# Two attention layers as one software-pipelined loop, with two pairs of projection chunks made adjacent

### What does this kernel compute?

```python
h = h + _L0_attn_ref(_layernorm(h), ...)     # first attention, heads of 16 ("B")
h = h + _L0_ffn_ref(_layernorm(h), ...)      # second attention ("C")
h = h + _L1_attn_ref(_layernorm(h), ...)     # third attention ("D")
h = h + _L1_ffn_ref(_layernorm(h), ...)      # masked MLP ("F")

# second: q and k normalised over their 64 elements, output of each head gated
qkv = (x @ qkv_w + qkv_b).reshape(B, N, 3, H, HD)
q = _layernorm(q, q_norm_w, q_norm_b); k = _layernorm(k, k_norm_w, k_norm_b)
attn = softmax(einsum('bhqd,bhkd->bhqk', q * scale, k))
o = einsum('bhqk,bhkd->bhqd', attn, v)
o = (masked_gates[..., None] * o).reshape(B, N, H * HD)   # gates: softmaxes of x, top 2 of 10
return o @ proj_w + proj_b

# third: q and k divided by the square root of a norm taken across the heads
q = q * rsqrt(norm(q, axis=1, keepdims=True) + EPS)
k = k * rsqrt(norm(k, axis=1, keepdims=True) + EPS)
scores = softmax(einsum('bhid,bhjd->bhij', q, k) / scale[:, None, None])
return einsum('bhij,bhjd->bhid', scores, v) ... @ w_out.T + b_out
```

### What was edited?

One object now runs the second and third attention as a loop over 44 groups, of which 0 to 21 belong to the second and 22 to 43 to the third. What differs between the two (weights, gates, the copies of q) is chosen by the group. The third attention's norm of a group waits for that group's residual of the second instead of for a barrier. The loads for the MLP start when the 22nd output has been made. In the round, TensorE's chunk 2 moves up to stand behind chunk 1, ahead of the first turn of q and k and the last turn of the probabilities; chunk 5 moves up to stand behind chunk 4, ahead of the third turn of q and k. ScalarE copies chunk 5 right behind chunk 4, ahead of the copies of those turns.

```diff
-    phases = ("B", "C", "D")
+    phases = ("B", "D")
...
-        for _ in C.tensor(pe):
-            pass
-        phase_end(pe, "C")
-        for _ in D.tensor(pe):
+        for _ in CD.tensor(pe):
             pass
         phase_end(pe, "D")
...
-        phase_end(sp, "C")
+
+        sp.wait_ge(CD.s["O"], GROUPS)
         F.load(sp, ins)
...
+        self.n = GROUPS if small else 2 * GROUPS
+        self.third = self.n - GROUPS
...
+    def at(self, g):
+
+        return self.kind if self.kind == "B" else "C" if g < GROUPS else "D"
+
+    def nth_of(self, g, second, third, k):
+
+        return min(g, GROUPS) * second + max(g - GROUPS, 0) * third + k + 1 if g >= 0 else 0
...
         def norm_stats(g):
 
             k = g % 2
-            dve.bn_stats(b.stats[k][:, :], self.h[:, g, :]).then_inc(s["stats"], 1)
+            if g >= GROUPS:
+                after(dve, s["h"], nth(g - GROUPS, 1, 0))
+            dve.bn_stats(b.stats[k][:, :], self.h[:, g % GROUPS, :]).then_inc(s["stats"], 1)
...
-        if kind == "D":
-            scale_q(0, 2)
-            scale_q(0, 3)
...
             if chunks:
                 copy_chunk(g + 2, 4)
-            if kind == "C" and more:
+                copy_chunk(g + 2, 5)
+            if more and self.at(g + 1) == "C":
                 copy_qk(g + 1, 2)
-            if chunks:
-                copy_chunk(g + 2, 5)
-            if kind == "C" and more:
                 copy_qk(g + 1, 3)
             if chunks:
                 roots(g + 2, 0)
...
-        for g in range(GROUPS + 1):
-            this, before, more, chunks = g < GROUPS, g > 0, g + 1 < GROUPS, g + 2 < GROUPS
+        for g in range(self.n + 1):
+            this, before, more, chunks = g < self.n, g > 0, g + 1 < self.n, g + 2 < self.n
             if g + 3 < self.x_turns:
                 turn_x(g + 3)
...
             if chunks:
                 project(g + 2, 1)
+                project(g + 2, 2)
             if more:
                 turn_qk(g + 1, 0)
             if before:
                 turn_p(g - 1, 2)
-            if chunks:
-                project(g + 2, 2)
-            if before:
                 values(g - 1, 0)
             if chunks:
                 project(g + 2, 3)
...
             if chunks:
                 project(g + 2, 4)
+                project(g + 2, 5)
             if more:
                 turn_qk(g + 1, 2)
-            if chunks:
-                project(g + 2, 5)
             if before:
                 output(g - 1)
             if more:
                 turn_qk(g + 1, 3)
```

More of the change, by code:

```diff
@@ L136, in build_in @@
     pA = phase_tokenizer(nc, ctx, sem, Plan(region), Plan(shared.first_end), bank, h, ones, loaded)
-    B = Attention("B", shared, weights=wB, wout=oB, bias=None, image_of=image_of, row_of=row_of, loaded=loaded, **common)
-    C = Attention("C", shared, weights=splitC, wout=oC, bias=out_bias[:, 0, :], qk_affine=qk_affine, **common)
+    B = Attention("B", shared, weights=wB, wout={"B": oB}, bias=None, image_of=image_of, row_of=row_of, loaded=loaded, **common)
     F = FeedForward(nc, sem, Plan(region), Plan(shared.end), Plan(small_at), oD_at, bank, h, ident, ones, loaded, wD_at)
-    D = Attention("D", shared, weights=splitD, wout=oD, bias=out_bias[:, 1, :], head_scale=head_scale, tail=F, **common)
+    CD = Attention("CD", shared, weights={"C": splitC, "D": splitD}, wout={"C": oC, "D": oD},
+                   bias={"C": out_bias[:, 0, :], "D": out_bias[:, 1, :]}, qk_affine=qk_affine, head_scale=head_scale,
+                   tail=F, **common)
     stored = sem("stored")
@@ L196, in _ @@
         phase_end(act, "B")
[L197 to L200, removed]
+        for _ in CD.scalar(act):
             pass
@@ L214, in _ @@
         phase_end(dve, "B")
[L215 to L218, removed]
+        for _ in CD.vector(dve):
             pass
@@ L228, in _ @@
         phase_end(pool, "B")
-        C.gpsimd(pool)
-        phase_end(pool, "C")
-        D.gpsimd(pool)
+        CD.gpsimd(pool)
         phase_end(pool, "D")
@@ L597, in __init__ @@
         self.qk_uses = 2 if small else 4
-        self.qk_act = 4 if kind == "C" else 2
-        self.x_turns = GROUPS + 7 if tail else GROUPS
+        self.qk_act = 2 if small else 4
+        self.x_turns = self.n + 7 if tail else self.n
         self.turns = [("x", g, 0) for g in range(3)] + [("qk", 0, u) for u in range(self.qk_uses)]
-        for g in range(GROUPS + 1) if small else ():
-            before, more = g > 0, g + 1 < GROUPS
+        for g in range(self.n + 1) if small else ():
+            before, more = g > 0, g + 1 < self.n
             self.turns += [("qk", g + 1, 0)] if more else []
             self.turns += [("p", g - 1, 0)] if before else []
-            self.turns += [("x", g + 3, 0)] if g + 3 < GROUPS else []
+            self.turns += [("x", g + 3, 0)] if g + 3 < self.n else []
             self.turns += [("p", g - 1, 1)] if before else []
@@ L611, in __init__ @@
             self.turns += [("p", g - 1, 2)] if before else []
-        for g in range(GROUPS + 1) if not small else ():
-            before, more = g > 0, g + 1 < GROUPS
+        for g in range(self.n + 1) if not small else ():
+            before, more = g > 0, g + 1 < self.n
             self.turns += [("x", g + 3, 0)] if g + 3 < self.x_turns else []
@@ L618, in __init__ @@
             self.turns += [("qk", g + 1, u) for u in range(1, self.qk_uses)] if more else []
-        self.turns += [("x", n, 0) for n in range(GROUPS + 4, self.x_turns)]
+        self.turns += [("x", n, 0) for n in range(self.n + 4, self.x_turns)]
         self.vd = 32 if small else 64
@@ L641, in by_vector @@
     def by_vector(self, turn):
-        return turn[0] == "qk" and (self.kind == "D" and turn[2] >= 2 or self.kind == "B" and turn[2] == 0)
+        kind = self.at(turn[1])
+        return turn[0] == "qk" and (kind == "D" and turn[2] >= 2 or kind == "B" and turn[2] == 0)
     def banks_of(self, turn):
@@ L706, in norm_apply @@
             k = g % 2
-            x = self.h[:, g, :]
+            x = self.h[:, g % GROUPS, :]
             after(dve, s["rstd"], nth(g, 1, 0))
@@ L723, in split_hi @@
             dve.tensor_copy(b.xh[k][:, :, :], b.xt[g % 3][:, 0:2, :]).then_inc(s["xh"], 1)
-            if kind == "C":
+            if self.at(g) == "C":
                 dve.tensor_copy(b.xe[k][0:LO, :], b.xt[g % 3][0:LO, 1, :]).then_inc(s["xh"], 1)
@@ L741, in normalise @@
             v = b.raw[k][:, 768 * m:768 * m + 768].rearrange("p (a d) -> p a d", d=64)
-            if kind == "C":
-                after(dve, s["norm"], nth(g, 4, 2 * m + 1))
+            if self.at(g) == "C":
+                after(dve, s["norm"], self.nth_of(g, 4, 8, 2 * m + 1))
                 r = b.rn[k][:, 12 * m:12 * m + 12].unsqueeze(2).to_broadcast([GT, 12, 64])
             else:
-                after(dve, s["norm"], nth(g, 8, 4 * m + 3))
+                after(dve, s["norm"], self.nth_of(g, 4, 8, 4 * m + 3))
                 r = b.rn[k][:, 64 * m:64 * m + 64].unsqueeze(1).to_broadcast([GT, 12, 64])
@@ L787, in tail_stats @@
                 t, k = self.tail, f % 2
-                after(dve, s["h"], nth(f, 1, 0))
+                after(dve, s["h"], nth(f + self.third, 1, 0))
                 dve.bn_stats(t.stats[k][:, :], self.h[:, f, :]).then_inc(t.s["stats"], 1)
@@ L794, in tail_apply @@
             if self.tail and 0 <= f < GROUPS:
-                t, k, n = self.tail, f % 2, f + 7
+                t, k, n = self.tail, f % 2, f + self.third + 7
                 after(dve, t.s["rstd"], f + 1)
@@ L803, in tail_split @@
             if self.tail and 0 <= f < GROUPS:
-                t, n = self.tail, f + 7
+                t, n = self.tail, f + self.third + 7
                 x = b.xt[n % 3][:, 2:4, :]
@@ L892, in gates @@
                    .then_inc(s["gate_d"], 1)
-        if kind == "C":
+        if kind != "B":
             for k in range(2):
@@ L948, in vector @@
                         normalise(n, m)
-            if kind == "C" and n == 0:
+            if kind != "B" and n == 0:
                 for part in range(self.gate_parts):
                     gates(0, part)
-        if kind == "D":
-            scale_q(0, 2)
-            scale_q(0, 3)
         if kind == "B":
@@ L983, in vector @@
             return
-        for g in range(GROUPS):
+        for g in range(self.n):
             def gate_step(part):
-                if kind == "C" and g + 1 < GROUPS:
+                if self.at(g + 1) == "C":
                     gates(g + 1, part)
-            more, more2, more3 = g + 1 < GROUPS, g + 2 < GROUPS, g + 3 < GROUPS
+            more, more2, more3 = g + 1 < self.n, g + 2 < self.n, g + 3 < self.n
             gate_step(0)
             row_max(g, 0)
-            if kind != "B" and more3:
+            if more3:
                 split_hi(g + 3)
@@ L997, in vector @@
             gate_step(2)
-            if g + 4 < GROUPS:
+            if g + 4 < self.n:
                 norm_apply(g + 4)
```

(103 more changed lines are left out.)

7 lines of the change are left out of this document (4 added, 3 removed).

### What does the profiler show before the change?

The page is one execution under the profiler, slowest core; times in us unless marked ns, Lnnn a source line. Parts: engine busy times, 40 slices in busy tenths (PEclk is TensorE's granted clock), DMA queues, the critical chain, the costliest instruction groups (busy, mean ns, idle before and its releaser), DMA issues.

```text
span 1287.6 us, 26630 instructions
## 1 busy us (share of the span) xinstructions
PE 1176.4 (91%) x8874; PEld 1011.5 (79%) x8874; DVE 936.9 (73%) x2392; ACT 863.4 (67%) x3158; POOL 456.7 (35%) x477
## 2 busy tenths in 40 slices
PE   6998879886899999999879999999987998999998
PEld 3996657665788888888667888888874776999998
DVE  5668988974788998888447788888774788455433
ACT  1667788882688888888538888888874644344322
POOL 0001111202443443334034434444423500888754
PEclk8999999996899999999789999999997899999999
DMA  9302002000000000000030000000002442334200
GB/s 372 136 2 75 1 2 75 2 1 1 1 2 2 2 2 2 2 1 2 1 77 1 2 2 1 2 1 2 1 2 72 181 179 97 111 118 135 64 11 16
DMA packets 25459, 56.50 MB, mean 44 GB/s; under 512 B 4078, under 2 KB 21982, under 8 KB 24030
## 3 DMA queue, kind: packets, MB, share of 16 engines
q1 hardware_dynamic: 25324, 54.80, 12.7%
HBM read 39.97 MB, written 14.82 MB: 43 GB/s over the span
## 4 chain that ended last, share of the span: by engine, by line
PE 44%; DVE 19%; ACT 10%; issue 4%; POOL 1%; DVEq 0%; POOLq 0%; ACTq 0%
PE bank L1472 7%; ACT t_p L1212 4%; DVE f_eq L1870 4%; PE bank L1437 4%; DVE t_p L772 3%; PE bank L1416 3%; PE bank L1446 3%; PE bank L1396 2%; DVE t_raw L748 2%; PE bank L1979 2%; PE bank L1975 2%; PE bank L1980 2%; PE bank L1977 2%; PE bank L1976 2%; DVE t_nmax L755 2%
## 5 line engine op out<-in xcount | busy, mean ns | idle before, releaser
L1212 ACT ACTIVATE t_p<-bank,t_nmax 108x108 f32<-108x108 f32 x792 | 270.4, 370 | 35.3 <-DVE t_nmax L755 35.1
L1058 POOL TENSOR_TENSOR t_sq<-t_raw 108x768 f32<-108x768 f32 x88 | 155.8, 1770 | 136.3 <-ACT t_raw L1162 136.0
L2104 POOL TENSOR_TENSOR f_hid_lo<-f_hid,f_hid_hi 128x432 fp32r<-128x432 f32 (+2 forms) x144 | 143.4, 1015 | 107.4 <-ACT f_hid_hi L2090 106.9
L1212 ACT ACTIVATION_READ_ACCUMULATOR t_p<-bank,t_nmax 108x1 f32 x792 | 178.3, 225 | 0.0
L755 DVE TENSOR_REDUCE t_nmax<-bank 108x2 f32<-108x216 f32 (+1 forms) x242 | 122.0, 519 | 56.0 <-PE bank L1437 38.5
L772 DVE TENSOR_TENSOR t_p<-t_p,t_rinv 108x432 f32<-108x432 f32 x198 | 155.0, 783 | 6.8
L2090 ACT CAST f_hid_hi<-f_hid 128x432 fp32r<-128x432 f32 (+2 forms) x144 | 72.5, 515 | 114.7 <-DVE f_hid L2061 94.8
L1220 ACT COPY t_pT<-bank 108x432 f32<-108x432 f32 x198 | 107.0, 542 | 37.3 <-PE bank L1446 37.1
L1446 PE MATMUL bank<-ident,t_p 108*108 108x108 f32 x792 | 110.4, 263 | 23.0 <-ACT t_pT L1220 21.5
L1446 PEld LDWEIGHTS bank<-ident,t_p 108*108 108x108 f32 x792 | 82.7, 134 | 55.4 <-ACT t_pT L1220 36.1
L2061 DVE SCALAR_TENSOR_TENSOR f_hid<-bank,f_maskT 128x432 f32<-128x432 f32 (+2 forms) x77 | 39.6, 515 | 97.7 <-PE bank L1936 92.3
(11 more groups left out here) (228 smaller groups left out, 3340.2 us busy)
## 6 DMA issues: line engine op xcount, KB each, us to landing
spilled<-f_slot SPq DMA_DIRECT2D x59, 216.0 KB, 1.9
f_slot<-spilled SPq DMA_DIRECT2D x59, 216.0 KB, 2.5
A_x<-in_x SPq DMA_DIRECT2D x5, 1728.0 KB, 18.5
A_w<-in_tok_w SPq DMA_DIRECT2D x5, 768.0 KB, 7.1
f_raw_down<-in_w_proj SPq DMA_DIRECT2D x1, 2304.0 KB, 10.5
out_tokens<-h SPq DMA_DIRECT2D x21, 81.0 KB
f_raw<-in_w_mfc SPq DMA_DIRECT2D x3, 512.0 KB, 4.6
f_raw<-in_w_mfc SPq DMA_DIRECT2D x6, 256.0 KB, 5.9
```

Source lines behind the costliest of these rows:

```text
L1058: pool.tensor_tensor(sq, v, v, ALU.mult).then_inc(s["sq"], 1)
L1212: act.activation(b.p[g % 2][:, m, :], self.scores_of(g, m), ACT.Exp, bias=b.nmax[:, m:m + 1], accum_out=b.rsum[:, m:m + 1]).then_inc(s["ex ...
L2104: pool.tensor_tensor(self.hid_lo[m % 4][:, c], self.hid[m % 4][:, c], self.hid_hi[m % 4][:, c].bitcast(F32), ALU.subtract).then_inc(s["lo" ...
```

### How fast was the old version?

| what | value |
|---|---|
| time, median of 3 | 1285.55 us |
| profiled execution, its own time | 1289.5 us |
| its span | 1287.6 us |
| busy over the span: TensorE matmul, VectorE, ScalarE, GpSimd | 1176.4, 936.9, 863.4, 456.7 us |
| chain that ended last, shares of the span: TensorE, VectorE, ScalarE, issue | 44%, 19%, 10%, 4% |
| 400 to 680 us: TensorE, VectorE, ScalarE busy | 260.25, 220.17, 211.34 us |
| 760 to 1000 us: TensorE, VectorE, ScalarE busy | 224.18, 182.39, 189.47 us |

### What happened to the run time?

Run time went down by 2.8%.

The changed kernel takes 1248.59 us (median of 4, 1248.06 to 1250.72) against 1285.28 us for the kernel before: a ratio of 0.9723, 95% interval 0.9701 to 0.9744, or 36.7 us. The prediction was 1250 us.

The account below looks back on a forecast made before the run. The prediction took TensorE to have almost no room in both attentions, at about 14 us per group. It summed 1285.55 - 32 (seam) - 5 + 2 (chunk 5) = 1250.5 us and forecast 1250 us, 1242 to 1258.

Parts of the forecast that it names:

- the seam: Between second and third attention: draining, barrier and refilling on the chain that sets the end; one loop removes 32 us.
- Chunk 5 in the second attention: Its five matmuls, put ahead of TensorE's wait for the normalised second half, can fill that wait; 5 us saved.
- Chunk 5 in the third attention: It stays behind ScalarE's copy of chunk 2; the copy that scales q starts 0.9 us later; 2 us lost.
- The prediction's other side: Projection ahead of turned queries and keys lengthens all 44 groups by 0.9 us: 40 us back, 1293 us; slower given 0.02.

### Why was the prediction right?

**The main cause.** The gain is the seam between the two attentions. In the kernel before, the first scores of the second attention's group 19 and those of the third attention's first group, three rounds later, lay 73.75 us apart; in the changed kernel they lie 41.16 us apart. With the single loop alone, projection chunks in their old order, it was 42.12 us and the kernel took 1258.45 us; with the new chunk order alone, in two loops, it was 73.65 us and the kernel took 1280.09 us, against 1285.61 us for the kernel before beside them. Joining the loops thus removes the seam, and the order of the chunks does not.

**The size of the seam.** The prediction counted two rounds of 13.9 us on from the scores of group 20 and called the rest, 32 us, the seam. Its 13.9 us is the mean of rounds of 14.13, 13.93 and 13.58 us, the last of the second attention; a steady round took 14.11 us. 32.6 us went away from group 19 to 22, a part of which, some 1 us, is the shorter rounds of the new order. About 2 us come back: the old refill projected two groups before the first scores, so that the round behind it took 11.58 us, and with one loop there is no such short round. From group 19 on, the single loop alone saved 29.6 us in the profiles.

Where the seam was, from 614 to 674 us, TensorE was busy for 44.6 of 60 us at a granted clock of 0.69 to 0.88, the mean of a stretch partly at 2.4 and partly at 1.2 GHz: the matmuls of a projection chunk came 0.32 us apart at 672 us and 0.18 us apart elsewhere. In the changed kernel the same place is at 1.00. The Trainium skill, in "TensorE: Matmul & The Clock Gate", part 1, under "What's actually happening", says that a hardware block sets the clock by how busy the engine has been of late; the trace agrees, with the clock low where the engine drained and refilled and full where it never stopped. How much of the 32.6 us the lower clock made, and how much the waits, no run separates.

The barrier itself was cheap, as the trace has it. The last residual of the second attention ended at 646.30 us and VectorE's next instruction began 0.13 us later. The cost was the chain of first steps behind it, 28 us to the first scores at 674.28: norm, turn, projection, squares, sums, roots, normalisation, turn, each waiting for the one before, and ahead of it the rounds that emptied.

**Chunk 5 in the second attention: right, a little small.** The prediction said that chunk 5, put ahead of TensorE's wait for the normalised half of q and k, would fill that wait, and counted 5 us. The 18 steady rounds became 6.6 us shorter (14.11 to 13.75 us each). With chunk 5 alone put back they were 14.14 us, although chunk 2 kept its new place, and the kernel took 1255.67 us. TensorE's busy time between 400 and 560 us went from 157.34 to 160.00 us. The prediction spread the 8.9 us of idle time before the turns evenly, 0.4 us a round, and took off a margin. In fact a steady round of the second attention had 0.24 us of it, and 3.9 us stood in three rounds at the ends of the loops. Yet the wait cost more than that idle time: from the last matmul ahead of it to the turn it was 0.57 us from start to start, and 0.18 us behind chunk 5, so 0.39 us, close to the 0.36 us by which the round fell. The 0.4 us came out nearly right for a reason that the prediction did not have.

That the engine could not help itself follows from order: chunk 5's matmuls started behind the waiting turn, at 595.54 us against 595.29. The Trainium skill, in the same page under "Step-by-step: what each phase is for", says that matmuls stay in program order; in the rounds read here the trace agrees.

**Chunk 5 in the third attention: the delay right, the loss too large.** The prediction said that TensorE's wait for ScalarE's copy of chunk 2, which holds up chunk 4 there, would stay as it was, that only the turned q would come later, and counted 2 us lost. The turned q did come later: VectorE's wait before it scales q went from 19.5 to 34.7 us in all, the chain moved from TensorE to VectorE, and the middle rounds went from 14.12 to 14.28 us. With chunk 5 put back in the third attention alone these rounds were 14.13 us again. The two kernels show how the delay travels, in the round of group 34 counted from its scores: the scaling starts 1.03 us later in the changed kernel and, what is left of that delay in the round behind it, the row maxima 0.38 us, ScalarE's first exponentials and its copy of chunk 2 0.21 us, and TensorE's wait for that copy is 0.37 us instead of 0.21. So the wait ahead of chunk 4 did not stay as it was, and its 0.16 us is what the round grew by. Yet with chunk 5 put back the 21 rounds were only 1.0 us shorter in all and the kernel took 1248.15 us, 0.4 us less than the changed one, which is within the spread of the two. The longer rounds in the middle were mostly paid back by shorter ones at either end.

**The rival that did not come.** The prediction's other side, 1293 us, needed every one of 44 rounds to grow by a chunk's 0.9 us. The second attention's shrank, and the third's grew by 0.16 us at most points, because the rest of the delay went into waits that VectorE and ScalarE had in the round anyway: VectorE's 0.31 us before a reciprocal was gone, and ScalarE's 0.74 us before a copy of turned probabilities became 0.36 us.

**How good the sum was.** The terms as measured, 29.6 for the loop, 6.6 for chunk 5 in the second attention, less 1.0 in the third, give 35.2 us; the prediction's 32, 5 and 2 give 35. That these agree so closely is luck: the loop was put 2.4 us too high, chunk 5 1.6 us too low in the second attention and its loss 1 us too high in the third, and the errors cancel. The medians moved by 36.7 us. The rest is within the spread of the executions: the kernel with the single loop alone went from 1253.84 to 1260.82 us, for a reason that stays open.

### What carries over to other kernels?

Price a phase boundary by the output of the bottleneck engine: take the first scores (or any once-a-round event) of the last full round, add whole rounds to where the next phase's first would fall, and subtract from where it does; then expect some of it back, here 2 us, since work done in the refill was not wasted. A wait inside an engine's list is filled by moving work that is ready to stand before it. What is to be had is read from one steady round, from start to start of the instructions on either side of the wait; the page's sum of idle time also holds the rounds in which a loop fills and empties. The same move can delay another engine that waits for the item pushed back, so look at the chain of each phase that shares the loop, and count rounds at both ends before multiplying a longer round by their number.

### What did the runs show of the hardware that was not expected?

A wait cost TensorE more than the idle time that the profile shows before it: 0.24 us of idle time stood where the matmul ahead of the wait and the one behind it started 0.57 us apart, against 0.18 us without a wait, a loss of 0.39 us. The loads for the MLP, at 171 GB/s over 14 us and beside full rounds, left TensorE's busy time at 13.79 us, the same as in the stretch before.
